# The sums of the 16-expert mixture moved into the last attention's first steps, and the buffers, roots, sums and mask bias around it

### What does this kernel compute?

```
x += tanh(g) * attn0(ln(x), ctx, mask)     # 16 heads x 128, masked softmax
...
x += tanh(g) * (shared(ln(x)) + sum over 4 of 16 experts)
q, k, v = ln(x) @ Wq + bq, ctx @ Wk + bk, ctx @ Wv + bv
q, k = _ln(q, qn_w, qn_b), _ln(k, kn_w, kn_b)        # (t - m) * rsqrt(v + 1e-6) * w + b over 16 values
x += tanh(g) * (softmax(q k^T / 4) v @ Wo + bo)      # main keys and "dca" keys have own k, v weights
p = softmax(ln(x) @ Wr.T); w, sel = top_k(p, 8)
x += tanh(g) * sum_e w_e * ((silu(ln(x) @ Wg_e) * (ln(x) @ Wu_e)) @ Wd_e)     # 64 experts, 96 wide
```

### What does the change do?

Six things are changed together. The mask bias of the first attention is no longer put into PSUM by a bf16 product with a row of ones; VectorE adds it to the scores there. Of the 16-expert mixture's four groups of sums, only the first is added and normalised before the last attention; the other three follow in its steps -8 to 9, and their loads go to buffers of their own. The root of the q and k variances is taken by ScalarE as exp(-0.5 ln v), with one Newton step on VectorE, in place of a power on GpSimd. The routed rows have three buffers in place of two. The 64 experts' rows are added to three tables in place of two, with 12 rather than 8 row loads ahead, and expert weights in loads of 2 rather than 4 experts; their first loads are issued inside the attention. The third table is zeroed at the start and loaded and added at the end.

```diff
+            self.chain = signal("attn_chain", HEADS * (2 if rms else 4))
...
-                    mm(B5, ones_b[:], mask_bias[:, tok(S.of(i))], True, False)
                 for b in range(TB):
                     if A.rms:
                         keys = kr_sb[:, bass.ds(S.of(i) % 2, 1), i % HEADS, b * P:(b + 1) * P].rearrange("p n c -> p (n c)")
                     else:
                         keys = CTXT[:, bass.ds(S.of(i) * W + b * P, P)]
-                    last = mm(B5[:, b * P:(b + 1) * P], q_sb[:, i % 2, b * P:(b + 1) * P], keys, A.rms, True)
+                    last = mm(B5[:, b * P:(b + 1) * P], q_sb[:, i % 2, b * P:(b + 1) * P], keys)
...
+                if not A.rms:
+                    link(nc.vector.tensor_tensor(B5, B5, mask_bias[:, tok(S.of(h))], ALU.add))
...
-    t_sums = [CTX_FLAT] + [tile(WK, 2048 * i, 2048) for i in range(3)]
+    t_sums = [CTX_FLAT] + [tile(R2, 9216 + 2048 * i, 2048) for i in range(3)]
...
+    AC = 3
...
-    acc = [nc.dram_tensor(f"moe_sum{i}", ((B + 1) * P, D), F32, kind="Internal").ap() for i in range(2)]
+    acc = [nc.dram_tensor(f"moe_sum{i}", ((B + 1) * P, D), F32, kind="Internal").ap() for i in range(AC)]
...
-        for s in range(NS):
-            for k in range(KD):
-                if k == 0 and s:
-                    done(pe, xnt_ready, NS * 6 + s - 1, 1)
-                tail_pe_xn(pe, NS * 6 + s, k)
+        for k in range(KD):
+            tail_pe_xn(pe, NS * 6, k)
 
     def sums_act(act, F):
-        for s in range(NS):
-            for k in range(KD):
-                tail_act(act, NS * 6 + s, s, k)
+        for k in range(KD):
+            tail_act(act, NS * 6, 0, k)
+
+    def sum_dve(dve, F, s):
+        dve.wait_ge(sum_in[s], 64)
+        x = X[:, s * TB:(s + 1) * TB, :].rearrange("p t d -> p (t d)")
+        both = t_sums[s].rearrange("p (i c) -> p i c", i=2)
+        nc.vector.tensor_tensor(both[:, 0, :], both[:, 0, :], both[:, 1, :], ALU.add).then_inc(F.moved.sem, 1)
+        done(dve, F.moved, s, 0)
+        done(dve, y_added, NS * 6 + s, 1)
+        nc.vector.scalar_tensor_tensor(x, both[:, 0, :], gates[:, 6:7], x, ALU.mult, ALU.add).then_inc(F.moved.sem, 1)
+
+    def sum_stats_dve(dve, F, s):
+        done(dve, F.moved, s, 1)
+        tail_dve_stats(dve, NS * 6 + s, s)
+
+    def sum_norm_dve(dve, s):
+        n = NS * 6 + s
+        done(dve, xn_tr, n - 1, KD - 1)
+        tail_dve_norm(dve, n, s)
 
     def sums_dve(dve, F):
         for j in range(2):
             tail_dve_add(dve, NS * 7 - 1, NS - 1, j)
-        for s in range(NS + 1):
-            if s < NS:
-                dve.wait_ge(sum_in[s], 64)
-                x = X[:, s * TB:(s + 1) * TB, :].rearrange("p t d -> p (t d)")
-                both = t_sums[s].rearrange("p (i c) -> p i c", i=2)
-                nc.vector.tensor_tensor(both[:, 0, :], both[:, 0, :], both[:, 1, :], ALU.add).then_inc(F.moved.sem, 1)
-                done(dve, F.moved, s, 0)
-                done(dve, y_added, NS * 6 + s, 1)
-                nc.vector.scalar_tensor_tensor(x, both[:, 0, :], gates[:, 6:7], x, ALU.mult, ALU.add).then_inc(F.moved.sem, 1)
-            if s >= 1:
-                n = NS * 6 + s - 1
-                done(dve, xn_tr, n - 1, KD - 1)
-                tail_dve_norm(dve, n, s - 1)
-            if s < NS:
-                done(dve, F.moved, s, 1)
-                tail_dve_stats(dve, NS * 6 + s, s)
-
+        sum_dve(dve, F, 0)
+        sum_stats_dve(dve, F, 0)
+        sum_norm_dve(dve, 0)
+
+    SUM_STEPS = (None, -8, -2, 4)
+    SUM_TURNS = {-5: (1, 0), -3: (1, 1), 1: (2, 0), 2: (2, 1), 7: (3, 0), 9: (3, 1)}
+    SUM_FREED = {-4: (1, 0), 0: (1, 1), 4: (2, 1), 8: (3, 0), 12: (3, 1)}
+
+    def later_sums_pe(pe, t):
+        if t in SUM_TURNS:
+            s, k = SUM_TURNS[t]
+            n = NS * 6 + s
+            done(pe, xn_ready, n, 0)
+            if k:
+                done(pe, xnt_ready, n, 0)
+            if t >= TURN_AT:
+                done(pe, l3_qk_ready, (t - TURN_AT) // 4, 0)
+            for x in range(TB):
+                last = nc.tensor.transpose(Y[0][:, x * P:(x + 1) * P], XN[:, x, k * P:(k + 1) * P], ident[:])
+            last.then_inc(xn_tr.sem, 1)
+
+    def later_sums_act(act, t):
+        if t in SUM_TURNS:
+            s, k = SUM_TURNS[t]
+            n = NS * 6 + s
+            done(act, xn_tr, n, k)
+            nc.scalar.activation(XNT[:, k, tok(s)], Y[0], ACT.Copy).then_inc(xnt_ready.sem, 1)
+
+    def later_sums_dve(dve, F, t):
+        for s in range(1, NS):
+            if t == SUM_STEPS[s]:
+                sum_dve(dve, F, s)
+            if t == SUM_STEPS[s] + 1:
+                sum_stats_dve(dve, F, s)
+            if t == SUM_STEPS[s] + 2:
+                sum_norm_dve(dve, s)
+
+    def later_sums_pool(pool, t):
+        for s in range(1, NS):
+            if t == SUM_STEPS[s] + 1:
+                tail_pool(pool, NS * 6 + s)
...
+    RB = 3
...
+            if t in SUM_FREED:
+                s, k = SUM_FREED[t]
+                done(pe, xnt_ready, NS * 6 + s, k)
...
+        b = due(t, VAR_AT, 4, B)
+        if b is not None:
+            done(act, l3_var_ready, b, 0)
+            nc.scalar.activation(l3_t[:, 2 + b % 2, :], l3_var[:, b % 2, :], ACT.Ln).then_inc(l3_ln_ready.sem, 1)
+            done(act, l3_ln_ready, b, 0)
+            done(act, l3_n_ready, b - 2, 0)
+            nc.scalar.activation(l3_r[:, b % 2, :], l3_t[:, 2 + b % 2, :], ACT.Exp, scale=-0.5).then_inc(l3_r_ready.sem, 1)
...
-            done(dve, l3_r_ready, b - 2, 0)
...
+            v, r, t1, t2 = l3_var[:, b % 2, :], l3_r[:, b % 2, :], l3_t[:, 0, :], l3_t[:, 1, :]
+            link = Chain(dve, l3_var_chain, b, 1)
+            link(nc.vector.tensor_tensor(t1, r, r, ALU.mult))
+            link(nc.vector.scalar_tensor_tensor(t2, t1, -0.5, v, ALU.mult, ALU.mult))
+            link(nc.vector.scalar_tensor_tensor(r, t2, 1.5, r, ALU.add, ALU.mult))
+            link.close()
...
-            if g >= 2:
-                done(dve, rows_written[g % 2], g // 2, -1)
+            if g >= RB:
+                done(dve, rows_written[g % RB], g // RB, -1)
             for x in range(2):
...
-            b = due(t, VAR_AT, 4, B)
-            if b is not None:
-                done(pool, l3_var_ready, b, 0)
-                done(pool, l3_n_ready, b - 2, 0)
-                nc.gpsimd.tensor_tensor(out=l3_r[:, b % 2, :], in0=l3_var[:, b % 2, :], in1=neg_half[:, 0:32], op=ALU.pow)\
-                    .then_inc(l3_r_ready.sem, 1)
+            later_sums_pool(pool, t)
...
+            if b == TB - 1:
+                f3_loads(sp)
+
+    XR = 12
...
-    QE = 4
+    QE = 2
...
+    f3_slot_u = room(RB * 2 * L3K, U32).rearrange("p (n t k) -> p n t k", n=RB, t=2)
...
-        sp.wait_ge(F2.y_mm.sem, F2.y_mm.value(F2.groups - 1, TG - 1))
-        sp.dma_start(f3_wr_raw, a["L3_ffn_router_weight"]).then_inc(in_f3r, 16)
+        done(sp, F2.moved, NS - 1, 1)
...
-                done(sp, f3_added[e % 2], 0, 16 * ((e - XR) // 2) + 15)
+                done(sp, f3_added[(e - XR) % AC], 0, 16 * ((e - XR) // AC) + 15)
...
-            done(pool, f3_added[e % 2], 0, 16 * (e // 2) - 1)
-            nc.gpsimd.indirect_dma_start(acc[e % 2], bass.IndirectOffsetOnAxis(ap=f3_xe[:, e % XR, D:D + 1].bitcast(U32), axis=0),
+            if e >= AC:
+                done(pool, f3_added[e % AC], 0, 16 * (e // AC) - 1)
+            nc.gpsimd.indirect_dma_start(acc[e % AC], bass.IndirectOffsetOnAxis(ap=f3_xe[:, e % XR, D:D + 1].bitcast(U32), axis=0),
                                          f3_y[:, e % YR, :], None,
-                                         bounds_check=(B + 1) * P - 1, compute_op=ALU.add).then_inc(f3_added[e % 2].sem, 16)
+                                         bounds_check=(B + 1) * P - 1, compute_op=ALU.add).then_inc(f3_added[e % AC].sem, 16)
...
-                    done(dve, f3_added[e % 2], 0, 16 * ((e - YR) // 2) + 15)
+                    done(dve, f3_added[(e - YR) % AC], 0, 16 * ((e - YR) // AC) + 15)
...
-            dve.wait_ge(sum_in[j], 96)
-            nc.vector.tensor_tensor(f3_sum[0][:, b], f3_sum[0][:, b], f3_sum[1][:, b], ALU.add).then_inc(sum_chain, 1)
-            dve.wait_ge(sum_chain, j + 1)
+            dve.wait_ge(sum_in[j], 64 + 16 * AC)
+            for i in range(1, AC):
+                nc.vector.tensor_tensor(f3_sum[0][:, b], f3_sum[0][:, b], f3_sum[i][:, b], ALU.add).then_inc(sum_chain, 1)
+                dve.wait_ge(sum_chain, j * (AC - 1) + i)
...
         l3_setup_pool(pool, ordered)
-        for s in range(NS):
-            tail_pool(pool, NS * 6 + s)
+        tail_pool(pool, NS * 6)
...
-        nc.vector.memset(mask_bias, 0.0)
-        nc.vector.memset(ones_b[:], 0.0).then_inc(const_made, 1)
-        dve.wait_ge(const_made, 2)
-        nc.vector.memset(ones_b[0:1, :], 1.0).then_inc(const_made, 1)
-        dve.wait_ge(in_small, 64)
-        nc.vector.tensor_scalar(mask_bias[0:1, :], mask_row[0:1, :], 1.0, NEG_BIG, ALU.subtract, ALU.mult).then_inc(mask_ready, 1)
```

(79 more changed lines are left out.)

### What does the profiler show before the change?

One profiled execution on the slowest core, in us unless ns is written; L12 is line 12 of the kernel. 1 busy time (PEld: TensorE's weight loads), 2 busy tenths in 40 slices (PEclk: granted clock), 3 DMA queues, 4 the chain that ended last, 5 costly groups with the idle time before them and its releaser, 6 DMA issues.

```text
span 2663.4 us, 37680 instructions
## 1 busy us (share of the span) xinstructions
PE 2210.3 (83%) x11482; PEld 1545.2 (58%) x11513; DVE 1232.2 (46%) x3409; ACT 1150.0 (43%) x3509; POOL 1057.8 (40%) x899
## 2 busy tenths in 40 slices
PE   5999999789999969869999998889985878734663
PEld 4666667657667636546666565456653656523553
DVE  2433433466766653355555553433344565531212
ACT  3444444245545533346655554323332665511111
POOL 1211111033344344534445453125563357655443
PEclk8999999899999989989999999999995999866777
DMA  9999000200000034510000001436654012104877
GB/s 353 357 351 335 11 1 1 64 1 1 1 18 18 5 95 83 114 62 1 1 1 24 11 34 57 119 100 102 103 100 125 9 49 70 55 9 97 173 156 170
DMA packets 213905, 228.85 MB, mean 86 GB/s; under 512 B 30860, under 2 KB 205604, under 8 KB 212942
## 3 DMA queue, kind: packets, MB, share of 16 engines
q1 hardware_dynamic: 176462, 178.30, 22.3%
q0 software_dynamic: 37248, 48.14, 10.0%
HBM read 93.26 MB, written 141.62 MB: 88 GB/s over the span
## 4 chain that ended last, share of the span: by engine, by line
PE 25%; issue 9%; DMA 8%; POOL 7%; DVE 6%; ACT 2%; SPq 1%; POOLq 0%; DVEq 0%; ACTq 0%
PE ps L130 20%; DMA moe_sum<-work 5%; POOL f_rows L2783 4%; POOL weights L2630 2%; DMA work<-f_rows 1%; PE ps L554 1%; PE ps L582 1%; PE ps L1871 1%; PE ps L1886 1%; POOL rk L439 1%; DMA f_rows<-ctx,weights 1%; ACT work L639 1%; PE ps L408 1%; PE ps L1636 0%; DVE mx L689 0%
## 5 line engine op out<-in xcount | busy, mean ns | idle before, releaser
L130 PE MATMUL ps<-weights,work 128*128 128x126 f32 (+7 forms) x3328 | 705.1, 346 | 26.6 <-ACT weights L2474 12.8
L130 PEld LDWEIGHTS ps<-weights,work 128*128 128x128 f32 (+2 forms) x3328 | 476.6, 196 | 81.1 <-issue 26.0
L130 PE MATMUL ps<-work,weights 128*128 128x512 f32 (+3 forms) x1456 | 504.6, 475 | 2.7 <-ACT work L648 2.7
L130 PE MATMUL ps<-xn_T,weights 128*128 128x512 f32 (+5 forms) x1056 | 382.2, 497 | 13.1 <-DVE weights L1148 6.7
L130 PEld LDWEIGHTS ps<-work,weights 128*128 128x128 f32 (+2 forms) x1456 | 234.8, 196 | 89.9 <-issue 75.3
L1949 POOL DMA_INDIRECT f_sum<-work x120 | 184.9, 1541 | 193.2 <-ACT work L1910 172.2
L724 POOL TENSOR_TENSOR work<-work,rinv 128x512 f32<-128x512 f32 x128 | 133.3, 1041 | 305.3 <-DVE rinv L674 282.1
L130 PEld LDWEIGHTS ps<-xn_T,weights 128*128 128x128 f32 (+3 forms) x1056 | 167.0, 190 | 114.5 <-issue 97.0
L1020 POOL TENSOR_TENSOR work<-weights,head_sel 128x512 f32<-128x512 f32 x128 | 134.3, 1053 | 228.1 <-PE ps L130 200.2
L970 ACT ACTIVATE work<-ps,n_negm 128x128 f32<-128x128 f32 x512 | 145.2, 370 | 133.9 <-DVE n_negm L997 130.4
L639 ACT ACTIVATE work<-ps,negm,rq 128x128 f32<-128x128 f32 x256 | 113.7, 454 | 148.5 <-DVE negm L692 148.5
(11 more groups left out here) (317 smaller groups left out, 3507.3 us busy)
## 6 DMA issues: line engine op xcount, KB each, us to landing
f_rows<-weights SPq DMA_DIRECT2D x25, 2176.0 KB, 19.5
work<-f_rows SPq DMA_DIRECT2D x120, 136.0 KB, 2.5
weights<-in_L_ffn_gate_up_proj SPq DMA_DIRECT2D x16, 768.0 KB, 6.4
f_rows<-weights SPq DMA_DIRECT2D x4, 2592.0 KB, 24.4
work<-f_rows SPq DMA_DIRECT2D x64, 162.0 KB, 2.7
f_sum<-weights SPq DMA_DIRECT2D x4, 2176.0 KB, 16.3
weights<-in_L_ffn_W SPq DMA_DIRECT2D x96, 88.0 KB
weights<-in_L_ffn_down_proj SPq DMA_DIRECT2D x16, 384.0 KB, 8.2
```

The costliest lines, as they stand in the source:

```text
L130: return nc.tensor.matmul(out, lhsT, rhs, start=start, stop=stop, skip_group_check=True)
```

### How fast was the old version?

| | |
|---|---|
| median of 3 runs | 2668.92 us (2661.15 to 2670.46) |
| profiled execution | 2665.14 us, span 2663.4 us |
| PE (TensorE) busy | 2210.3 us, 83% |
| DVE (VectorE) / ACT (ScalarE) / POOL (GpSimd) busy | 46% / 43% / 40% |
| granted TensorE clock, mean | 0.918 of full |
| DMA | 228.85 MB, mean 86 GB/s |
| chain that ended last: PE / issue / DMA / POOL / DVE | 25% / 9% / 8% / 7% / 6% |

### What was expected?

Bounds taken: TensorE in the first attention (129.4 of 130 us busy) and the last (119 of 160), DMA for the experts (157 us). 14 + 17 + 40 + 40 - 6 = 105 us off 2668.9 gave 2564 us, range 2510 to 2605.

### What happened to the run time?

Change in run time: -4.0%.

The changed kernel takes 2561.11 us (median of 4 runs, 2559.68 to 2563.32) against 2669.66 us (2661.15 to 2670.46) before: ratio 0.9601, 95% interval 0.958 to 0.9622. The prediction was 2564 us, in a range of 2510 to 2605.

The account below looks back on a forecast made before the run.

Parts of the forecast that it names:

- The mask bias on VectorE: First attention: taking 64 bias products off TensorE saves 0.22 us each after overlap, 14 us in all.
- The sums out of the serial stretch: Between the 16-expert mixture and the last attention: three of VectorE's four groups leave the path, about 17 us.
- The last attention's own gain: Last attention, 401 us: power off the chain and third row buffer gain 40 us, counting likely table loads.
- GpSimd's power of 5.44 us a batch: Last attention: the power, for each of 16 batches, stands in the chain before the batch's q and k.
- The table loads: Last attention, ScalarE: if Ln and Exp share no table, two loads of 1.283 us a batch, 41 us in all.
- The 70 us without loads: Last attention: the gain over its 401 us if Ln and Exp needed no extra table loads; 40 us was counted instead.
- The experts' stage: 64 experts: a third table takes away most of GpSimd's scatter-add wait; 175 us expected, 40 less.
- The wait of 73.5 us for the same table: 64 experts: GpSimd waits 73.5 us for the scatter-add before on the same table; a third table removes most.
- The bound of 157 us: 64 experts: DMA queues busy 0.73 of 215 us, so the stage takes 157 us at least.
- The third table at the end: End of the kernel: loading a third table adds 2 MB, costing 6 us.

### Why was the prediction right in its sum, and where its terms were not?

**What made the kernel faster.** The time fell by 109 us (2669.66 to 2561.11), and two causes carry most of it: in the stage of the 64 experts a third table of sums together with deeper prefetch, and in the last attention a third buffer for the routed rows. In the profiles the experts' stage is 56 us shorter (215.1 to 158.7), for 8 us more at the end; with two tables it takes 33.7 us more again, with the old prefetch 25.3 us more. The third row buffer alone, put into the kernel before, brought it from 2665.43 (on the same chip) to 2629.79 us, and taken out of the changed kernel it cost 41 us (2602.10). The moved sums gave 15 us more in the changed kernel, the mask bias 10. The stretches are from one trace each; where nothing in a stretch differed, they were up to 6 us apart.

**The mask bias on VectorE: 14 us predicted, 10.1 us measured.** The mechanism was right. TensorE was busy 129.4 of 130 us there and stays so (130.0), and VectorE takes up the add of 0.7 us a step. The mis-sized number is the net gain of the swap: 10.1 us over 64 steps is 0.16 us each, not 0.22, against 379 ns that the profile shows for one product. In the profile before, one such product starts at 304.60 us and the next products at 304.81, 0.21 us later, so the recorded 379 ns overlap what follows; what took the other 0.05 us a step, the add on VectorE or something else, no run separates.

**The sums out of the serial stretch: 17 us predicted, 15 us measured.** The four groups ran one after another on VectorE with TensorE mostly idle; three of them moved into steps in which VectorE has room. The attention's exponentials, first to last, are as long with the moved sums (266.5 us) as without (265.4 us), and the stretch is 15.4 us shorter. With the power on GpSimd the stretch fell by only 8.6 us (394.7 to 386.1), between two kernels that differ in the bias and the experts' parts too.

**The last attention's own gain: 40 us predicted; the size fits, the reasons given do not.** The stretch fell by 49 us, 34 with the sums' 15 us set aside. The prediction put GpSimd's power of 5.44 us a batch into the chain of each batch and named the row buffer, without a price, only beside it. With the power back on GpSimd and three row buffers kept, the attention took 386.1 us against 385.3: the new root gained nothing. The profile before had shown GpSimd idle for 98.3 us ahead of the powers, waiting for VectorE, so GpSimd's queue had not fallen behind. VectorE had two waits of like length: 36.6 us for the power and 40.5 us for the row writes of two pairs ago. The second cost 40 us, the first about 10 at most. With the third buffer alone the first one stayed (42.0 us), the second went, and the attention was 39.7 us shorter; with two buffers in the changed kernel the second came back (41.4 us), and the attention was 42.5 us longer. From 434.4 us the third buffer alone gives 394.7, all but the root 386.1, and the root with its table loads 385.3.

**The table loads: predicted to cost 30 of 70 us; they cost 9.** That they would come was right: ScalarE loads a table before every Ln and again before the Exp behind it, 32 loads of 1.283 us. Most of the 41 us fall into time in which ScalarE, busy 52% before, would have waited; with Copy in place of Ln, which leaves the logarithm out, the attention is 8.9 us shorter. They also account for a new root that gained nothing: without the loads the attention is 9.7 us shorter than with the power (376.4 against 386.1), one trace each. The 70 us without loads were too high by 27 (49.1 and 8.9 less the sums' 15.4 make 42.6), the cost of the loads by 21, so two errors cancelled for the most part. The Trainium skill (ScalarE: Activation LUTs, "Table sets: the hidden batching unit") says that ln and then exp take one load, since one set holds both; by that rule there would have been one load here instead of 32. The trace has 16 at each of the two functions, and the measurement decides: in this kernel a second load stands before every Exp behind an Ln.

**The experts' stage: 175 us predicted, 158.7 us measured.** The wait of 73.5 us for the same table was the right row. The bound of 157 us from the DMA's busy time (0.73 of 215 us) was not a floor: the same 33 MB now keep the DMA busy for 0.92 x 159 = 146 us. What the prediction lacked was the prefetch, for which it gave nothing. TensorE's waits for rows in this stage were 118.8 us before, 40.2 of them the first one; with 12 row loads ahead only 1 us remains beyond the first. Going back to 8 row loads ahead costs 11.3 us, going back to weight loads of 4 experts 11.1 us, both 25.3 us. What sets the 158.7 us is open: the DMA is nearly full, and VectorE now waits 57.1 us (1.5 before) for scatter-adds that still read one of four buffers of results; no run gave it more buffers. The Trainium skill (DMA: Bandwidth & Descriptors, "Rules for kernel authors") gives the reason why more tables are the way to more scatter-adds in flight: an accumulating DMA may not run beside another access of the same bytes, so the next on a table has to wait for the semaphore of the one before. The traces show the price of that wait, 41.5 us with two tables and 9.4 us with three; no run here put two on one table at once.

**The third table at the end: 6 us predicted, 7.7 us measured,** and 6.8 us came back with two tables.

**The sum.** 14 + 17 + 40 + 40 - 6 = 105 us was predicted. Measured by their stages the same terms are 10 + 15 + 34 + 56 - 8 = 107 us. That the forecast of 2564 us lay within 3 us of 2561.11 is luck: four terms erred one way by 2 to 6 us each, the experts' by 16 the other way, and the errors on the root, the buffer and the loads met in one term. The stretches of the two profiled executions show 4 us ahead of the attention, 49 in it, 56 with the experts, less 8 at the end, 102 us of span; the bias gain of 10 us is partly hidden in the first stretch, since that stretch wanders by 7 us between traces of like code.

### What carries over to other kernels?

An operation that stands in the chain of waits isn't yet a cost. VectorE waited some 40 us for an arithmetic result and some 40 us for a free buffer; one constant that gave it a third buffer was worth 40 us, and a new root, which ended the other wait, gave about 10 us, which its own table loads took back. A run that adds only the buffer tells the two apart. Where scatter-adds wait for one another on the same table, count the tables, but also the loads kept in flight beside them: a third table gave 34 us and the prefetch 25, and together they make up the stage's 56; that the first loads are also issued earlier was not tried by itself, and this sum leaves little for it. A busy time on an engine that waits half of the stage, such as 41 us of table loads, can cost well below its sum, here 9 us.

### What did the runs show of the hardware?

With the power back on GpSimd, ScalarE was busy 44.2 of 68 us in place of 57.7 and TensorE's granted clock was 0.97 in place of 1.00, and the attention took the same time (386.1 and 385.3 us). In the experts' stage the granted clock rose from 0.79 to 0.90 of full speed while TensorE's idle time shrank from 81 to 43 us, and its 768 matmuls took 116.1 instead of 133.8 us. The amount of idle time is not all of it: with 8 row loads ahead and with weights in loads of 4 experts the stage took the same 170 us, with TensorE busy 121.4 and 123.6 us, but the clock was 0.90 in the one and 0.83 in the other. Not expected was that scatter-adds cost each other so little: the median landing went from 4.1 us before to 4.8 with three tables and the old prefetch and to 5.8 in the changed kernel, while the DMA moved 154, 180 and 208 GB/s. Up to the end of the 16-expert mixture eight traces of code that is the same but for the zeroing of the third table differ by 7.3 us (1978.5 to 1985.8), as much as some terms of the prediction.
